# Layers of a recommendation tower: a last block of 64 samples, undivided weight tiles for blocks of 128, and an order planned with another instruction-fetch model

**Profiler page.** How to read it: one execution, slowest core, us unless ns; L and a number is a source line. 1 busy time by engine, 2 the same in 40 slices (tenths; PEclk the granted TensorE clock), 3 DMA queues, 4 the chain that set the end, 5 groups by cost and what they waited for, 6 DMA issues and landing times.

```text
span 106.4 us, 3893 instructions
## 1 busy us (share of the span) xinstructions
PE 97.3 (91%) x1652; PEld 79.1 (74%) x1653; DVE 72.6 (68%) x201; ACT 63.1 (59%) x131; POOL 66.3 (62%) x72
## 2 busy tenths in 40 slices
PE   5969889999999999999799999999997998978991
PEld 2326568888888767888599979897886986957880
DVE  4679999999999999995048999402291157197210
ACT  3369796877968955427321969504278149649523
POOL 3177787787777777877777777777777775000000
PEclk9999999999999999999999999999999999999999
DMA  2899958779788858458752122221211122000000
GB/s 41 259 362 387 314 109 337 201 210 330 197 255 315 213 197 240 94 138 253 233 175 55 49 55 57 65 63 49 55 49 55 49 59 68 12 0 6 6 0 7
DMA packets 6907, 14.96 MB, mean 141 GB/s; under 512 B 1973, under 2 KB 2101, under 8 KB 6875
## 3 DMA queue, kind: packets, MB, share of 16 engines
q1 hardware_dynamic: 4554, 9.99, 27.5%
q0 software_dynamic: 2048, 4.20, 16.0%
q10 hardware_dynamic: 288, 0.52, 1.6%
HBM read 14.70 MB, written 0.00 MB: 138 GB/s over the span
## 4 chain that ended last, share of the span: by engine, by line
PE 36%; POOL 33%; DMA 15%; issue 12%; ACT 1%; DVE 0%; ACTq 0%
POOL gathered L306 33%; DMA gathered<-in_table,row_ids 12%; PE p L537 9%; PE p L555 7%; PE p_z L512 7%; PE p_t L495 5%; PE p_z L518 4%; DMA ids_raw<-in_gather_ids 3%; PE p L563 2%; ACT h L433 1%; PE p_t L555 1%; PE p_z L571 1%; PE p_t L563 0%; DVE ids_clamped L318 0%; DVE row_ids L321 0%
## 5 line engine op out<-in xcount | busy, mean ns | idle before, releaser
L306 POOL DMA_INDIRECT gathered<-in_table,row_ids x64 | 65.4, 1022 | 22.5 <-issue 18.0
L331 DVE TENSOR_SCALAR mask<-hot_shifted 128x512 fp32r<-128x512 f32 x86 | 32.1, 435 | 1.0 <-ACT hot_shifted L390 1.0
L479 PE MATMUL p<-mask,high 128*128 128x512 f32 x86 | 27.5, 400 | 1.0 <-ACT high L401 1.0
L485 PE MATMUL p<-mask,low 128*128 128x512 f32 x86 | 27.3, 397 | 0.5 <-DVE low L340 0.4
L485 PEld LDWEIGHTS p<-mask,low 128*128 128x128 f32 x86 | 15.9, 188 | 5.2 <-DVE low L340 2.1
L479 PEld LDWEIGHTS p<-mask,high 128*128 128x128 f32 x86 | 15.6, 188 | 5.0 <-ACT high L401 1.9
L537 PE MATMUL p<-z,w_sb 128*64 128x128 f32 (+2 forms) x384 | 17.5, 249 | 1.5 <-issue 1.0
L537 PEld LDWEIGHTS p<-z,w_sb 128*64 128x64 f32 x384 | 16.4, 137 | 2.7 <-DVE z L235 1.6
L401 ACT CAST high<-tab 128x512 fp32r<-128x512 f32 (+1 forms) x20 | 12.2, 651 | 5.1 <-DMA tab<-in_hot_table 5.1
L406 ACT COPY emb<-p 128x512 f32<-128x512 f32 (+1 forms) x10 | 10.6, 1063 | 7.1 <-PE p L485 7.1
L340 DVE TENSOR_TENSOR low<-tab,high 128x512 fp32r<-128x512 f32 (+1 forms) x20 | 14.4, 719 | 0.2 <-ACT high L401 0.2
(11 more groups left out here) (39 smaller groups left out, 69.1 us busy)
## 6 DMA issues: line engine op xcount, KB each, us to landing
tab<-in_hot_table SPq DMA_DIRECT2D x5, 512.0 KB, 4.0
hot_raw<-in_hot_ids SPq DMA_DIRECT2D x9, 256.0 KB, 5.2
tab<-in_hot_table SPq DMA_DIRECT2D x3, 640.0 KB, 4.3
w_sb<-in_w SPq DMA_DIRECT2D x6, 256.0 KB
gathered<-in_table,row_ids POOLq DMA_INDIRECT x64, 3.6
tab<-in_hot_table SPq DMA_DIRECT2D x3, 256.0 KB, 6.3
hot_raw<-in_hot_ids ACTq DMA_DIRECT2D x1, 256.0 KB, 4.1
tab<-in_hot_table ACTq DMA_DIRECT2D x1, 256.0 KB, 5.2
```

What stands on the lines that cost most here:

```text
L306: nc.gpsimd.indirect_dma_start(gathered[:, g % G_RING, :], None, table, bass.IndirectOffsetOnAxis(row_ids[:, g:g + 1], 0)).then_inc(gather ...
L331: nc.vector.tensor_scalar(mask[:, m % MASK_RING, :], hot_shifted[:, e % TABLE_RING, :], float(-c), None, ALU.is_equal).then_inc(mask_ready, 1)
L479: nc.tensor.matmul(p_1[:, e % 2, :], high[:, e % TABLE_RING, c * D:(c + 1) * D], mask[:, m % MASK_RING, :], start=(c == 0), stop=False)
L485: nc.tensor.matmul(p_1[:, e % 2, :], low[:, e % TABLE_RING, c * D:(c + 1) * D], mask[:, m % MASK_RING, :], start=False, stop=(c == HC[e] - ...
```

**Old kernel.**

| what | before |
|---|---|
| time, median of 3 (lowest to highest) | 108.69 us (108.42 to 108.81) |
| the profiled execution's own time | 108.28 us |
| span of the profiled execution | 106.4 us |
| TensorE matmuls busy | 97.3 us, 91% of the span |
| VectorE / ScalarE / GpSimd busy | 72.6 / 63.1 / 66.3 us |
| last indirect DMA issued (end on GpSimd) | 89.57 us |
| layer 2 of a block of 128 (L555, 32 records) | 1.97 us |
| layer 2 of the block of 64, and of the first block of 32 | 1.15 and 1.10 us |
| last matmul of layer 3, last copy of y | end 104.61 and 104.82 us |

**Task.**

```python
e = jnp.stack([tbl_0[ids[:, 0]], ..., tbl_25[ids[:, 25]]], axis=1)   # (512, 26, 128)
combined = jnp.concatenate([e, r_dense_x[:, None, :]], axis=1)       # (512, 27, 128)
z = jnp.einsum('bfd,bgd->bfg', combined, combined)[:, _TRIU_I, _TRIU_J]
h = jnp.concatenate([z, r_dense_x], axis=1)                          # 351 + 128 = 479
h = jnp.maximum(h @ W_top1 + b_top1, 0.0)                            # 512
h = jnp.maximum(h @ W_top2 + b_top2, 0.0)                            # 256
y = h @ W_top3                                                       # (512, 1)
```

**Change tried.** The last two blocks of 32 samples become one of 64; the three blocks of 128 take undivided weight tiles in layers 1 and 2, the last block two halves in layer 2 where it took four quarters. Each block has its own copy of y. Layer outputs lie in PSUM without gaps (`block_samples(n)` apart and not 128). The ring of masks has 13 places and not 14. The planner books TensorE's instruction supply in pages of 256 instructions, 3.1 us each, where it booked 72 instructions per us with 350 ahead, and nine jobs have a priority set by hand. The paired steps are the same eight. No order of the new plan is shown here.

```diff
-BLOCK_AT = [0, 128, 256, 384, B - 2 * PAD, B - PAD, B]
+BLOCK_AT = [0,128,256,384,448,512]
 BLOCKS = len(BLOCK_AT) - 1
-BN = 128
-Y_AT = [0, 256, B - PAD, B]
-TILES1 = [2] * BLOCKS
-TILES2 = [2] * (BLOCKS - 1) + [4]
+TILES1 = [1,1,1,2,2]
+TILES2 = [1,1,1,2,2]
...
-MASK_RING = 14
+MASK_RING = 13
...
+BN = max(block_samples(n) for n in range(BLOCKS))
+def banks(n):
+    return 1 if C1 * block_samples(n) <= 512 else 2
+def blocks_read(n):
+    return n if n > 0 and max(banks(n), banks(n - 1)) > 1 else n - 1
...
+        def l1_columns(n, c):
+            size = block_samples(n)
+            if banks(n) == 1:
+                return p_1[:, n % 2, c * size:(c + 1) * size]
+            return p_1[:, c // 2, c % 2 * size:(c % 2 + 1) * size]
...
+        def p_2_of(n):
+            return p_2 if n < BLOCKS - 1 else p_t[:, STEPS % T_RING]
+        def l2_columns(n, m):
+            return p_2_of(n)[:, m * block_samples(n):(m + 1) * block_samples(n)]
+        def l3_columns(n):
+            return p_2_of(n)[0:1, 0:block_samples(n)]
...
-            sp.wait_ge(y_ready, len(Y_AT) - 1)
+            sp.wait_ge(y_ready, BLOCKS)
...
-            def y_out(i):
-                act.wait_ge(l3_done, last_block_of_y(i) + 1)
-                first, end = Y_AT[i:i + 2]
-                nc.scalar.copy(y[:, first:end], l3_columns(i, first, end)).then_inc(y_ready, 1)
+            def y_out(n):
+                act.wait_ge(l3_done, n + 1)
+                nc.scalar.copy(y[:, BLOCK_AT[n]:BLOCK_AT[n + 1]], l3_columns(n)).then_inc(y_ready, 1)
...
-                if n >= L_RING:
-                    pe.wait_ge(h1_low_ready, n - L_RING + 1)
-                    pe.wait_ge(h1_high_ready, n - L_RING + 1)
+                if blocks_read(n) > 0:
+                    pe.wait_ge(h1_low_ready, blocks_read(n))
+                    pe.wait_ge(h1_high_ready, blocks_read(n))
...
                 elif n >= 1:
-                    pe.wait_ge(h2_ready, n)
-                    if y_of(n) > 0:
-                        pe.wait_ge(y_ready, y_of(n))
+                    pe.wait_ge(y_ready, n)
...
-FETCH_RATE, FETCH_AHEAD = 72.0, 350
-FIRST_BY = {}
+PAGE, PAGE_TIME, PAGE_AT, WARM_COUNT = 256, 3.1, 214, 50
+FIRST_BY = {('layer3', 1): -10, ('spread_act', 3, 3): 2, ('t_copy', 15): -6, ('y_out', 2): 10, ('merge', 5): -8, ('layer2', 0): -8, ('interact', 4): 5, ('transpose', 14): 8, ('transpose', 11): -7}
...
-            fetched = min(FETCH_AHEAD, fetched + FETCH_RATE * gap)
-            time = max(time, (count - fetched) / FETCH_RATE)
-            fetched = min(FETCH_AHEAD, fetched + FETCH_RATE * time - count)
+            now, left, each = start, count, time / count
+            while left:
+                step = min(left, PAGE - (issued - PAGE_AT) % PAGE)
+                now, left, issued = now + step * each, left - step, issued + step
+                if (issued - PAGE_AT) % PAGE == 0:
+                    now = max(now, page_ready)
+                    page_ready = now + PAGE_TIME
+            time = now - start
```

More of the change, by code:

```diff
@@ L39 @@
 PAIR = 2
-PAIRED = range(0, 8)
+PAIRED = range(0,8)
 HALF = SLOTS // 2
@@ L145, in tower @@
         emb = sb("emb", [D, B, PAD], F32)
-        merged_pairs = sb("merged_pairs", [P, len(PAIRED_GROUPS), PAIR, MERGED], F32)
+        merged_pairs = sb("merged_pairs", [P, max(len(PAIRED_GROUPS), 1), PAIR, MERGED], F32)
         merged = sb("merged", [P, B // GROUP - len(PAIRED_GROUPS), MERGED], F32)
@@ L159, in tower @@
         p_z = pb("p_z", [P, Z_RING, 512], F32)
-        p_1 = pb("p_1", [P, L_RING, 512], F32)
+        p_1 = pb("p_1", [P, 2, 512], F32)
         p_2 = pb("p_2", [P, 512], F32)
@@ L236, in copy_to_z, with l1_all, h1_all @@
             last.then_inc(signal, 1)
-        def l1_columns(n, c, end):
-            return p_1[:, n % L_RING, c * BN:end * BN].rearrange("p (c n) -> p c n", n=BN)[:, :, 0:block_samples(n)]
-        def l2_columns(n, m):
[L244 to L250, removed]
+        def l1_columns(n, c):
[3 more added lines that the diff above has]
+            return p_1[:, c // 2, c % 2 * size:(c % 2 + 1) * size]
+        def l1_all(n, rows):
+            size = block_samples(n)
+            if banks(n) == 1:
+                return p_1[rows, n % 2, 0:C1 * size].rearrange("p (c n) -> p c n", c=C1)
+            return p_1[rows, :, 0:2 * size].rearrange("p b (c n) -> p b c n", c=2)
+        def h1_all(n, rows):
+            out = h1[rows, n % L_RING, :, 0:block_samples(n)]
+            return out if banks(n) == 1 else out.rearrange("p (b c) n -> p b c n", b=2)
+        def p_2_of(n):
+            return p_2 if n < BLOCKS - 1 else p_t[:, STEPS % T_RING]
+        def l2_columns(n, m):
+            return p_2_of(n)[:, m * block_samples(n):(m + 1) * block_samples(n)]
+        def l3_columns(n):
+            return p_2_of(n)[0:1, 0:block_samples(n)]
         def half(e, h):
@@ L355, in layer1_out @@
                 dve.wait_ge(l1_done, n + 1)
-                nc.vector.tensor_scalar(h1[0:64, n % L_RING, :, 0:block_samples(n)], l1_columns(n, 0, C1)[0:64],
+                nc.vector.tensor_scalar(h1_all(n, slice(0, 64)), l1_all(n, slice(0, 64)),
                                         0.0, None, ALU.max).then_inc(h1_low_ready, 1)
@@ L421, in layer1_out @@
                 act.wait_ge(l1_done, n + 1)
-                nc.scalar.activation(h1[64:128, n % L_RING, :, 0:block_samples(n)], l1_columns(n, 0, C1)[64:128],
+                nc.scalar.activation(h1_all(n, slice(64, 128)), l1_all(n, slice(64, 128)),
                                      ACT.Relu).then_inc(h1_high_ready, 1)
@@ L536, in layer1 @@
                         for i in range(0, P, rows):
-                            last = nc.tensor.matmul(l1_columns(n, c, c + 1)[i:i + rows, 0], w1_sb[:, t, c * P + i:c * P + i + rows],
+                            last = nc.tensor.matmul(l1_columns(n, c)[i:i + rows], w1_sb[:, t, c * P + i:c * P + i + rows],
                                                     z[:, t, BLOCK_AT[n]:BLOCK_AT[n + 1]], start=(t == 0), stop=(t == CQ - 1))
@@ L562, in layer3 @@
                 for c in range(C2):
-                    last = nc.tensor.matmul(l3_columns(y_of(n), BLOCK_AT[n], BLOCK_AT[n + 1]), w3_sb[:, c:c + 1],
+                    last = nc.tensor.matmul(l3_columns(n), w3_sb[:, c:c + 1],
                                             h2[:, n % L_RING, c, 0:block_samples(n)], start=(c == 0), stop=(c == C2 - 1))
@@ L598 @@
 HOT_EARLY, HOT_EARLY_FIRST = 0.45, {0: 0.9, 1: 0.1, 2: 0.85, 3: 0.0}
-FETCH_RATE, FETCH_AHEAD = 72.0, 350
-FIRST_BY = {}
+PAGE, PAGE_TIME, PAGE_AT, WARM_COUNT = 256, 3.1, 214, 50
+FIRST_BY = {('layer3', 1): -10, ('spread_act', 3, 3): 2, ('t_copy', 15): -6, ('y_out', 2): 10, ('merge', 5): -8, ('layer2', 0): -8, ('interact', 4): 5, ('transpose', 14): 8, ('transpose', 11): -7}
 FILL_LEAST, FILL_SPARE, FILL_TIME = 1.0, 0.4, 0.225
-LAYER1_TIME = {(128, 2): 3.68, (96, 2): 2.9, (64, 2): 2.1, (32, 2): 2.07, (32, 4): 1.1, (64, 4): 2.1}
-LAYER2_TIME = {(128, 2): 1.95, (96, 2): 1.5, (64, 2): 1.15, (32, 2): 1.13, (32, 4): 0.76}
+LAYER1_TIME = {(256, 1): 7.4, (192, 1): 5.7, (160, 1): 4.9, (128, 1): 4.1, (128, 2): 3.68, (96, 2): 2.87, (96, 1): 3.3, (64, 1): 2.4, (32, 1): 2.1, (64, 2): 2.1, (32, 2): 2.07, (32, 4): 1.15}
+LAYER2_TIME = {(256, 1): 3.7, (192, 1): 2.9, (160, 1): 2.5, (128, 1): 2.1, (128, 2): 1.95, (96, 2): 1.55, (96, 1): 1.7, (64, 1): 1.3, (32, 1): 1.15, (64, 2): 1.15, (32, 2): 1.13, (32, 4): 0.76}
 def landing(gathers):
@@ L631, in jobs @@
         e, c = CHUNKS[(i + 1) * HOT_PIECE - 1]
-        job(pe, 0.93, [("residue", e, int(c >= HC[e] // 2)), ("hot_copy", e - 2)], "hot", i, count=8)
+        job(pe, 0.93, [("residue", e, int(c >= HC[e] // 2)), ("hot_copy", e - 2)], "hot", i, count=8 + (c in (HC[e] - 1, HC[e] // 2 - 1)))
     job(act, 1.2, [("high", NH - 1, 1)], "x_copy", at=48.0)
@@ L635, in jobs @@
         n = len(step_gathers(k))
-        job(pe, 0.15 * n, [("t_copy", k - T_RING)], "transpose", k, at=landing(STEP_AT[k + 1]), count=2 * n)
+        job(pe, 0.15 * n, [("t_copy", k - T_RING)], "transpose", k, at=landing(STEP_AT[k + 1]), count=2 * n + 1)
         job(act, 0.17 + 0.11 * n, [("transpose", k)], "t_copy", k)
         paired = k in PAIRED
-        job(pe, (0.24 if paired else 0.16) * n, [("t_copy", k), ("hot_copy_rest",) if step_samples(k)[0] >= FIRST_PART else ("hot_copy", NH - 1), ("x_copy",), ("merge", k - Z_RING)], "interact", k, count=(16 if paired else 32) * n)
+        job(pe, (0.24 if paired else 0.16) * n, [("t_copy", k), ("hot_copy_rest",) if step_samples(k)[0] >= FIRST_PART else ("hot_copy", NH - 1), ("x_copy",), ("merge", k - Z_RING)], "interact", k, count=(16 if paired else 32) * n + 1)
         job(dve, 0.22 + (0.16 if paired else 0.105) * n, [("interact", k)], "merge", k)
@@ L648, in jobs @@
         job(pe, LAYER1_TIME[size, TILES1[n]], [("spread", n, LOW_QUADRANTS[-1]), ("spread_act", n, HIGH_QUADRANTS[-1]),
```

(15 more changed lines are left out.)

**Effect.** The kernel now needs 4.1% less time.

The changed kernel takes 104.15 us (103.88 to 104.67) against 108.62 us before, measured with it on one chip: a ratio of 0.9594, 95% interval 0.955 to 0.9638. The profiled execution took 104.67 us, the slowest of the four, with a span of 102.9 us; in the spans the gain is 3.5 us.

What follows compares the result with a forecast made beforehand. TensorE was taken to bound the kernel from about 53 us. Tiles +1.8 and moved layers -3.2 us, then the tail, gave an end at 103.0 against 104.8 us; less 0.7 us of gain, 107.6 us, range 106.2 to 109.3.

Steps and rivals of the forecast that it cites:

- TensorE is the bound behind 53 us: Whole kernel from about 53 us: TensorE works almost without a break and bounds the time where the change acts.
- Undivided tiles cost 0.6 us a block, 1.8 us in all: Layers 1 and 2 of the three blocks of 128: a loss of about 1.8 us, ahead of the last pair products.
- The planner fills the last spread with layers 1 and 2 of the block before: Tail: 2.1 + 1.15 us of layers move from ahead of the last products into ScalarE's 2.4 us last spread.
- my own sum: End of the last pair products: 96.7 + 1.8 - 3.2 = 95.3 us.
- what stands behind the last products: Tail after the last pair products: merges, spread, layer 1, ReLU, layer 2, ReLU, layer 3 and copy, ending at 103.0 us.
- The 0.7 us taken off for a less than ideal order: Tail: the gain of 103.0 against 104.8 us cut by some 0.7 us, set partly against fewer issue waits.
- The strongest way to the other side: Three blocks of 128: undivided tiles cost 4.2 us, 2.4 more than booked, about 110.0 us; chance of slower overall 0.20.

**Why the time fell by 4% and not by 1%.**

**The main cause.** Layers of 64 samples cost what layers of 32 cost (2.08 against 2.06 us in layer 1), so one last block takes 2.9 us of work off TensorE in the tail (12.18 to 9.31 us busy from 89.9 us on, about where the last indirect DMA is issued). Most of it becomes time only with a tail order that does all remaining pair products first, and layer 1 of the block before while the last spread runs. The last pair products then end at 92.78 in place of 96.69 us, an estimated 1.2 us behind the landing of the last rows where it was 5.7 us. Either half alone brings little: against the kernel before, the new block without tiles or new order gave a ratio of 0.989; two blocks of 32 with the tiles and the new priorities 0.993; both together, with the tiles, 0.959. With two blocks of 32 put back the kernel took 107.22 us, with the order's priorities taken out 107.15 us, against 104.15 us. Part of the first of these losses is the order's too: with two blocks of 32 the planner put layer 1 of the fourth block ahead of the last pair products, which ended 2.5 us later. How much the block brings in one fixed order is not shown.

**TensorE is the bound behind 53 us: held for the kernel before, and only in part for the changed one.** Going back to 32s costs 3.1 us for about 2.8 us more busy time. But the chain of waits of the changed kernel leaves TensorE for VectorE's spread of the third block (76.89 to 79.41 us) and for gathered rows that land at 89.68 us, and the last layer 1 begins with the end of ScalarE's spread.

**Undivided tiles cost 0.6 us a block, 1.8 us in all: wrong, and this is the step that failed.** The forecast booked this ahead of the last pair products. I had reasoned from the trace that 128 columns are paced by streaming (58 ns a record in halves), so one tile should take as long as two halves, and then booked a loss between that and the pace of the transposes. Layer 1 went from 3.7 to 3.8 us and layer 2 stayed at 2.0: about +0.3 us of busy time for all three blocks. Transposes, 0.59 us for four, are no measure for these matmuls. With the tiles alone changed the kernel before took 106.58 us, a ratio of 0.986 (0.979 to 0.993), and with halves put back the changed kernel took 104.77 us, a ratio of 0.971 where it had 0.959. So the tiles save 0.6 us by the times and 1.2 us by the ratios, and this term was off by 2.4 to 3.0 us. How they save is not settled: the waits on issue did not follow them, and the profiled execution with halves put back has the same span, 102.9 us. The Trainium skill, TensorEngine Tiling (Array Packing), section "When to Use Tiling", names column tiles for a stationary operand (here the weights) with a free dimension of 64 or less; the trace agrees that cutting 128 in two wins next to nothing in a layer (3.7 against 3.8 us).

**The planner fills the last spread with layers 1 and 2 of the block before: right for layer 1 only.** Layer 2 stands behind the last layer 1. Without the 1.8 us, my own sum puts the end of the last products at 93.5 us; they ended at 92.8. The kernel before paused for 0.23 and 0.69 us in the middle of a step's products, the new one not at all. These pauses went with the order: they were also absent with halves put back and with the priorities taken out, and present with the tiles alone and with the new block alone in halves. For what stands behind the last products I put 7.65 us; it is 8.5 us. Some 0.4 us of that is the spread, which ends 3.2 us behind the products (95.95 us) as ScalarE has the rest of the fourth block's spread to do first, and 0.4 us is that layer 2 of the last block waits on TensorE for that of the block before.

**The 0.7 us taken off for a less than ideal order: wrong way.** The order was as good as the sum had supposed. In the profiled executions the forecast stood for a last copy at 103.7 us, and it ended at 101.3: 2.4 of the 3.45 us by which the forecast of 107.6 us missed (1.8 for the tiles, 0.7 for this term and 0.7 for the earlier products, less 0.8 us behind them). A further 0.9 us is the choice of executions: the profiled one of before was 0.3 us below its median of 108.62, that of after 0.5 us above its own, and I had gone from the earlier median of 108.69. The rest is rounding.

**The strongest way to the other side (undivided tiles at the transposes' pace, 110.0 us): did not occur.** The real way to lose was one I had not named. With the priorities taken out, the transposes of step 14 stood ahead of work that was ready; TensorE waited 1.87 us for their rows, and in the profiled execution its clock then fell to 0.50 and a layer 2 took 2.94 us in place of 2.05. Four of ten executions had such a lower clock (mean 0.980 to 0.984) and took 107.89 to 108.57 us; the others took 106.59 to 107.17 us. Moving these transposes back gave 1.1 us (107.15 to 106.05), and the new tail on top another 1.3 us (to 104.78). The last 0.6 us to the changed kernel (1.3 us by the ratios, 0.971 against 0.959) lie between separate measurements, beside which the kernel before itself took 108.01 and 108.62 us, and, partly, in a lower clock of some executions; whether the order ahead of the tail has a part in them is not settled. A smaller ring of masks and the separate copies of y were not tried by themselves.

**What to carry to other kernels.**

Before cutting the last block small to shorten a tail, read what its matmuls cost at that size: where 32 and 64 columns take the same time, two small blocks double the matmul time of their layers on the engine that bounds the tail. When a block grows, its preparation grows too, so look for work of the block before that can stand in that wait, and hand the planner the order that does it. Where the last products follow the last fetched rows closely, as here by 1.2 us, little more is to be had from doing them earlier. And when a shape's price is bounded by two rows, go by the row whose operation is the same, not by one that only shares the shape.

**What the hardware showed beyond that.**

Layer 1 in halves takes 32 ns a record at 32 and at 64 columns (2.06 and 2.08 us for 64 records). The Trainium skill, TensorE: Matmul & The Clock Gate, section "Wait — 56ns, not 53.3ns?", tells of a floor of about 25 ns between starts however few the columns; here the pace with its weight loads is 32 ns, flat from 32 to 64 columns. The pair products, in tiles of 32 output columns, go below that floor: 64 records took 0.97 us before the change, 15 ns a record.

The granted clock fell to half in some executions, after different histories: behind a wait of 1.87 us that began at 85.1 us with the priorities taken out, and in the kernel with the later transposes and the new tail, where from 94.5 to 96.5 us it was 0.50 (1.2 GHz). Ahead of that fall stood waits of 0.2 to 0.8 us, and TensorE was busy for 0.98 us of the 2 us from 92 us on; in the changed kernel it was busy for 0.91 us of the same stretch, with the clock at 1.00 throughout. The fall cost 1.0 us (5.50 against 4.5 us for two layers 1).

A wait laid to "issue" can be a wait for data: TensorE's 0.52 us ahead of layer 1 of the third block before the change ended at 80.97 us, 0.1 us behind the end of ScalarE's spread (77.65 + 3.22). Only the gaps inside a group of products have no such partner.
